# Joining two norms before a mix: the second norm's factor moved to the gate, and the mixed sums kept as two f16 halves

## The chip, the core and the metric

The kernel runs on one core of a Trainium2 chip, in one launch. The metric is the device time of that launch in microseconds (us). The core has TensorE (PE: matmuls and, apart from them, weight loads PEld), VectorE (DVE), ScalarE (ACT), GpSimd (POOL) and SyncE (SP, which here only issues DMAs). The engines run side by side and wait for one another through counting semaphores. PSUM is the memory into which PE writes, SBUF the other one on the chip.

## What is computed

Two layers run on a tensor x of 384 x 384 tokens with 128 channels. The stages that the change touches belong to layer 0:

```python
xn = _layernorm(_gn(x), ln1_g, ln1_b)            # group norm, then a norm over channels
a1, a2, b1, b2 = jnp.split(xn @ W_proj, 4, axis=-1)
g  = sigmoid(xn @ W_gate)
a, b = sigmoid(a1) * a2, sigmoid(b1) * b2
ab = jnp.einsum('bikc,bjkc->bijc', a, b)         # the "mix", channel by channel
x1 = x + g * (_layernorm(ab, ln2_g, ln2_b) @ W_ab)
# layer 1, on _gn(x1): two projections, a second mix, and x1 added to it
```

Numbers that PE multiplies are held as two f16 halves, high and low; a product is three matmuls: high x high, high x low, low x high.

## The kernel before

Five stages follow each other, each a block of its own with a barrier of all engines between: weights and statistics (`prepare_weights`, `stats0`), the first projection (`project0`), the first mix (`mix`, L695, with `residual=None`), the join (`join0`, L896), and then the second projection and the second mix.

**First mix.** For each of 128 channels PE multiplies 384 x 384 by 384 x 384: 27 matmuls of 384 columns into three PSUM banks (L802 to L804), with two sets of banks in turn. ACT copies each bank to `o` in f32 (L819) and counts `evacuated`; then it squares the whole of `o` (L823), DVE adds `o` to S1 (L846) and POOL adds the squares to S2 (L835). SP stores `o` to `ab_sum` once `evacuated` says so (L774). The channels come in 16 chunks of eight. The operands of a chunk (eight pieces of 1152 KB, in two buffers) are loaded by the same SP in the same program order (L760): two pieces at the chunk's first and second channel, one at each of the next four, so each load stands behind the wait for the channel before it. After the last channel DVE works out the factor r = 1/sqrt(var + eps) of the second norm from S1 and S2, splits it into halves and SP stores it (L783).

**Join.** 96 tiles of 1536 tokens. SP keeps six tiles in flight: x, the sums `ab`, three rows of the first norm's factor r1 and two of the second's, r2. The row tiles are zeroed first by twelve memsets of DVE (L1112, L1113), and every load waits for all of them. PE spreads the rows over the partitions (L1019, L1021), DVE writes the normed values yn = (x + t) * r1 (L1129) and zn = ab * r2 (L1132), ACT rounds both to their high halves (L1069), POOL forms both low halves (L1104), PE multiplies by the gate's and by W_ab's halves (L1032 to L1034), ACT takes the sigmoid (L1075), DVE multiplies the value by it (L1140, with `v2`, the product of the norm's bias and W_ab) and adds x over the whole tile (L1148, with a running sum). ACT squares the result (L1082) for the next norm, and SP stores it. PE and DVE norm two tiles ahead of the one that they finish, and ACT and POOL split one tile ahead. Each engine's order is the order in which it is written in `step`.

Of the kernel before, what the change touches and what calls it, by code (L numbers as in the profile page):

```python
# [23 lines left out]
F32 = mybir.dt.float32  # L24
# [5 lines left out]
C = 128  # L30
# [37 lines left out]
def prepare_weights(nc, p, io):  # L68

    with ExitStack() as ctx:  # L70
# [7 lines left out]
        b1_bc = sb("b1_bc", [C, C], F32)  # L78
        psw = ctx.enter_context(nc.psum_tensor("psw", [C, 512], F32))
# [5 lines left out]
        with nc.Block() as block:  # L85
            @block.sync
            def _(sp):
                for dst, src in ((w_proj, io["W_proj"]), (w_gate, io["W_gate"]), (w_ab, io["W_ab"]),
                                 (vec, io["ln_vectors"]), (center, io["centering"]),
                                 (p.wa_t, io["WaT"]), (p.wb_t, io["WbT"]),  # L90
                                 (p.ident, io["identity"]),
# [5 lines left out]
            def _(dve):  # L97
                step = chained(dve, dve_step)
                dve.wait_ge(loaded, 16 * 11)
                step(dve.memset(p.ones[:, :], 1.0))  # L100
                step(dve.memset(p.half_ones[:, :], 1.0 / 64))
                step(dve.memset(p.s_rows[:, :], 0.0))
# [14 lines left out]
                step(dve.tensor_scalar(b1_bc[:, :], p.ones[:, :], vec[:, 1:2], None, ALU.mult))  # L117
                dve.sem_inc(ready, 1)
# [6 lines left out]
                step(dve.tensor_scalar(p.v2[:, :], psv[:, 1:2], WS, None, ALU.mult))  # L125
# [6 lines left out]
            def _(pe):  # L132
# [7 lines left out]
                pe.matmul(psv[:, 1:2], lhsT=w_ab[:, :], rhs=vec[:, 3:4], start=True, stop=True).then_inc(product, 1)  # L140
# [3 lines left out]
def stats0(nc, p, io):  # L144
# [8 lines left out]
    with ExitStack() as ctx:  # L153
# [32 lines left out]
        s3 = sb("s3", [C, 4], F16)  # L186
# [35 lines left out]
        with nc.Block() as block:  # L222
            @block.sync
            def _(sp):
# [33 lines left out]
                for row, half in enumerate((0, 1, 0)):  # L258
                    sp.dma_start(p.r1_rows[row].rearrange("(t p) k -> p t k", p=128),
                                 halves[:, half, :].rearrange("p (t k) -> p t k", t=KT)).then_inc(stored, 16)  # L260
# [47 lines left out]
            def _(pe):  # L308
# [36 lines left out]
                pe.transpose(psH[0:4, :], s3[:, :], p.ident16[:, :]).then_inc(prod, 1)  # L345
# [3 lines left out]
            def _(dve):  # L349
# [114 lines left out]
                step(dve.tensor_copy(s3[:, 0:1], p.st0[:, 0:1]))  # L464
                step(dve.tensor_copy(s3[:, 1:2], p.st0[:, 0:1]))
                step(dve.tensor_tensor(s3[:, 2:3], p.st0[:, 0:1], s3[:, 0:1], ALU.subtract))
                step(dve.memset(s3[:, 3:4], 0.0))
# [23 lines left out]
                step(dve.tensor_copy(p.s_rows[0:4, :], psH[0:4, :]))  # L491
# [3 lines left out]
def project0(nc, p, io):  # L495
# [6 lines left out]
    with ExitStack() as ctx:  # L502
# [30 lines left out]
        r1_of = p.r1_rows.rearrange("h (g m u) k -> u h g m k", m=QB, u=QT)  # L533
# [161 lines left out]
def mix(nc, p, name, out, residual):  # L695
# [8 lines left out]
    with ExitStack() as ctx:  # L704
# [4 lines left out]
        o = [sb(f"o{k}", [128, KT, N], F32) for k in range(OR)]  # L709
# [6 lines left out]
        out_v = out.rearrange("c (t p) j -> c p t j", p=128)  # L716
        sums = residual is None
        if sums:
# [3 lines left out]
            halves = sb("halves", [128, 2, ROW], F16)  # L722
            sq_ready = p.sem(f"{name}_sq_ready")
# [23 lines left out]
        with nc.Block() as block:  # L747
            @block.sync
            def _(sp):
# [17 lines left out]
                def body(i, more):  # L767
                    for n in range(BODY):
# [5 lines left out]
                        sp.dma_start(out_v[i * BODY + n], o[n % OR][:, :, :]).then_inc(stored[n % OR], 16)  # L774
# [755 lines left out]
```

## Time and profile before

| | |
|---|---|
| median of 3 runs | 4387.75 us (4383.96 to 4388.45) |
| the profiled execution | 4385.91 us, of which its span is 4384.1 us |
| first mix, first to last matmul | 574.3 us |
| from there to the first instruction of the join | 28.5 us |
| start of the join to the first sum x1 of a tile | 36.2 us |
| of that, from the first normed value (2038.04) | 19.2 us |
| first to last x1 (95 tiles) | 743.0 us, 7.82 us each |
| busy over the span | PE 86%, DVE 64%, ACT 59%, POOL 55% |

The span is what the trace covers. A start time and a duration of the timeline are read together: on DVE, ACT and PE the next instruction may start some 0.08 us before the one before it has ended, so the distance of two starts (here: the pitch) is what an instruction takes of the engine's time, and its duration is what an instruction that needs its result has to wait for.

### The profile page before, as it was taken

The numbers are of one execution on the slowest core, as the hardware profiler recorded it, in microseconds if no ns is written. First come the engines' busy times: TensorE is split into PE (matmuls) and PEld (weight loads), VectorE is DVE, ScalarE is ACT, GpSimd is POOL, SyncE is SP. The second block draws the span as 40 slices with busy tenths as digits, with TensorE's granted clock in tenths as the row PEclk, the third lists the DMA queues.
The fourth block names the chain that finished last, engine by engine and source line by source line (L and its number), as shares of the span: only waits on it lengthen the run. The fifth ranks groups of instructions, "written<-read, shape, count | busy, mean of one in ns | idle before, by whom it ended". The sixth has DMA issues, their size and how long they took to land. (4 is left out here: it accounts for less than half of the span.)

```text
span 4384.1 us, 77814 instructions
## 1 busy us (share of the span) xinstructions
PE 3750.8 (86%) x26789; PEld 2915.8 (67%) x26789; DVE 2803.3 (64%) x4010; ACT 2597.9 (59%) x3593; POOL 2412.5 (55%) x1223
## 2 busy tenths in 40 slices
PE   6995999999996999994777777579999996788787
PEld 3555888888885888882222222368888885676676
DVE  7985777777774323236999999878878862222222
ACT  6874777777774555554777787555666641222222
POOL 1114666666663555554888888699998940000000
PEclk9997999999998999997999999889999998899899
DMA  7765889898896999994888888599999989999998
GB/s 248 275 230 193 292 298 314 288 316 296 286 319 225 381 392 390 398 370 187 304 303 301 303 301 302 174 259 302 303 307 303 307 237 395 404 406 404 406 404 335
DMA packets 1106100, 1365.97 MB, mean 312 GB/s; under 512 B 25754, under 2 KB 964052, under 8 KB 1099828
## 3 DMA queue, kind: packets, MB, share of 16 engines
q1 hardware_dynamic: 1105972, 1364.25, 88.7%
q8 instruction: 82, 1.34, 0.1%
q14 instruction: 46, 0.38, 0.0%
HBM read 833.59 MB, written 530.55 MB: 311 GB/s over the span
## 5 line engine op out<-in xcount | busy, mean ns | idle before, releaser
L802 PE MATMUL mix_bank<-mix_pb,mix_pa 128*128 128x384 f16 x2304 | 767.6, 333 | 218.2 <-DMA mix_pa<-a_parts 217.3
L803 PE MATMUL mix_bank<-mix_pb,mix_pa 128*128 128x384 f16 x2304 | 765.6, 332 | 0.0
L804 PE MATMUL mix_bank<-mix_pb,mix_pa 128*128 128x384 f16 x2304 | 764.4, 332 | 0.0
L633 PE MATMUL zset<-const_rows,pj_rt 128*128 128x256 f16 x2304 | 628.7, 273 | 44.8 <-POOL pj_yl L612 44.8
L635 PE MATMUL zset<-wh,pj_yh 128*128 128x256 f16 x2304 | 628.6, 273 | 0.0
L637 PE MATMUL zset<-wh,pj_yl 128*128 128x256 f16 x2304 | 628.6, 273 | 0.0
L636 PE MATMUL zset<-wl,pj_yh 128*128 128x256 f16 x2304 | 628.6, 273 | 0.0
L687 DVE SCALAR_TENSOR_TENSOR zset<-zset,pj_sig 128x512 f32<-128x512 f32 x576 | 401.8, 699 | 267.8 <-ACT pj_sig L659 267.8
L891 DVE SCALAR_TENSOR_TENSOR mix_o<-mix_bank,mix_res 128x384 f32<-128x384 f32 x384 | 206.4, 555 | 563.4 <-PE mix_bank L804 403.7
L802 PEld LDWEIGHTS mix_bank<-mix_pb,mix_pa 128*128 128x128 f16 x2304 | 332.0, 144 | 281.5 <-issue 233.3
L876 ACT ACTIVATE mix_res<-mix_res,mix_st 128x1152 f32<-128x1152 f32 x128 | 173.1, 1352 | 577.5 <-DMA mix_res<-x 577.5
L612 POOL TENSOR_TENSOR pj_yl<-x_rows,pj_yh 128x512 f16<-128x512 f32 x288 | 333.3, 1157 | 315.6 <-ACT pj_yh L647 315.6
L835 POOL TENSOR_TENSOR mix_S<-mix_S,mix_sq 128x1152 f32<-128x1152 f32 x128 | 339.2, 2650 | 264.7 <-ACT mix_sq L823 264.7
L659 ACT ACTIVATE pj_sig<-zset 128x512 f32<-128x512 f32 x576 | 342.8, 597 | 218.9 <-PE zset L637 180.5
L846 DVE TENSOR_TENSOR mix_S<-mix_S,mix_o 128x1152 f32<-128x1152 f32 x128 | 173.8, 1358 | 427.3 <-ACT mix_o L819 427.3
L1104 POOL TENSOR_TENSOR join_yl<-join_yn,join_yh 128x1536 f16<-128x1536 f32 x96 | 360.3, 3753 | 142.9 <-ACT join_yh L1069 142.9
L1374 ACT ACTIVATE sq_stage<-sqbank 128x512 f16<-128x512 f32 x576 | 326.3, 596 | 183.8 <-PE sqbank L1328 182.5
L1339 POOL COPY sq_yth<-sq_yh 128x1024 f16<-128x1024 f16 x144 | 394.2, 2737 | 63.1 <-ACT sq_yh L1361 31.6
L1403 DVE TENSOR_TENSOR sq_stage<-sqbank,sq_stage 128x512 f16<-128x512 f32 x576 | 363.8, 679 | 58.4 <-ACT sq_stage L1374 57.6
L605 POOL TENSOR_TENSOR x_rows<-x_rows,r_rows 128x512 f32<-128x512 f32 x288 | 365.1, 1268 | 57.8 <-POOLq L222 57.8
L804 PEld LDWEIGHTS mix_bank<-mix_pb,mix_pa 128*128 128x128 f16 x2304 | 332.5, 144 | 54.6 <-issue 9.1
L803 PEld LDWEIGHTS mix_bank<-mix_pb,mix_pa 128*128 128x128 f16 x2304 | 332.2, 144 | 52.4 <-issue 9.9
(226 smaller groups left out, 9767.0 us busy)
## 6 DMA issues: line engine op xcount, KB each, us to landing
mix_pb<-b_parts SPq DMA_DIRECT2D x128, 1152.0 KB, 10.8
mix_pa<-a_parts SPq DMA_DIRECT2D x128, 1152.0 KB, 13.0
x_rows<-in_x SPq DMA_DIRECT2D x24, 3072.0 KB, 14.0
r_rows<-r_full SPq DMA_DIRECT2D x24, 3072.0 KB, 18.4
a_parts<-pj_stage_a SPq DMA_DIRECT2D x72, 1024.0 KB, 5.0
b_parts<-pj_stage_b SPq DMA_DIRECT2D x72, 1024.0 KB, 8.0
ab_sum<-mix_o SPq DMA_DIRECT2D x128, 576.0 KB, 9.7
join_x<-in_x SPq DMA_DIRECT2D x96, 768.0 KB
```

Source lines behind the costliest of these rows:

```text
L605: pool.tensor_tensor(at, at, r[k][:, t:t + QT, kt * 128:(kt + 1) * 128], ALU.mult).then_inc(normed, 1)
L633: pe.matmul(dst, lhsT=rt[k][:, t0 // QT, kt * 128:(kt + 1) * 128], rhs=p.const_rows[:, u, w], start=True, stop=False)
L635: pe.matmul(dst, lhsT=hi, rhs=p.wh[:, w], start=False, stop=False)
L636: pe.matmul(dst, lhsT=hi, rhs=p.wl[:, w], start=False, stop=False)
L637: last = pe.matmul(dst, lhsT=lo, rhs=p.wh[:, w], start=False, stop=True)
L687: dve.scalar_tensor_tensor(out=value, in0=value, scalar=1.0 / WS, in1=sig[:, n % 4, :, :], op0=ALU.mult, op1=ALU.mult).then_inc(prod_done, 1)
L802: pe.matmul(dst, lhsT=a_hi, rhs=b_hi, start=(kt == 0), stop=False)
L803: pe.matmul(dst, lhsT=a_hi, rhs=b_lo, start=False, stop=False)
L804: last = pe.matmul(dst, lhsT=a_lo, rhs=b_hi, start=False, stop=(kt == KT - 1))
L1104: pool.tensor_tensor(dst[k % 2][:, :], src[k % 2][:, :], h[k % 2][:, :], ALU.subtract).then_inc(lo, 1)
L1339: pool.tensor_copy(yth[k][:, :, at], yh[u % YR][:, :, :].rearrange("p r j -> p j r"))
L1403: dve.tensor_tensor(half_of(s, r, 1, m), bank_of(n, r), half_of(s, r, 0, m), ALU.subtract).then_inc(v_lo, 1)
```

## The change

In words:

- **First mix.** `o` holds two f16 halves instead of one f32 number, of the same size. ACT copies each bank to the high half and squares it straight from PSUM, bank by bank. DVE makes the low half from the bank and the high half, and adds the bank to S1: six instructions of 384 columns for each channel instead of one of 1152. `evacuated` is now counted by DVE, behind its last addition.
- **Mix's end.** DVE also forms var * r = sqrt(var + eps), as halves, and five rows instead of two are stored.
- **Join.** (ab * r2) @ W_ab + v2 is now r2 * (ab @ W_ab + v2 * sqrt(var + eps)). PE multiplies the loaded halves of `ab` as they are, with one more matmul for the v2 term (`v2_rows` times the rows of sqrt(var + eps)); the sigmoid is multiplied by r2 first. So zn, its rounding and its low half are gone. A tile is 4 rows of 384 tokens (1536, as before) and its work runs row by row. In the excerpt u counts the rows of a tile and n all rows. All eight rows of factors come in one load from `norm_rows`, and with them six memsets instead of twelve; the loads of x and `ab` wait for no memset, those of the rows for one each.
- **Last addition.** x is added by POOL, over the whole tile, without a sum. The running sum is now one of the gated products (the mean of x1 follows from it).
- **Weights.** One more small input, two more broadcasts, and five small DVE instructions for `v2_rows` instead of one; `s_rows` is one full transpose, so its memset is gone.

```diff
 def mix ...
             act.wait_ge(stored[n % OR], (i * (BODY // OR) + n // OR + 1) * 16)
-            act.wait_ge(s1_added, i * BODY + n + 1)
+            act.wait_ge(s2_added, i * BODY + n + 1)
             for t in range(KT):
                 act.wait_ge(mixed, i * (BODY * KT) + n * KT + t + 1)
-                last = act.activation(o[n % OR][:, t, :], bank[n % 2][t][:, 0:N], ACT.Copy)
-            last.then_inc(evacuated, 1)
-            act.wait_ge(evacuated, i * BODY + n + 3)
-            act.wait_ge(s2_added, i * BODY + n + 1)
-            act.activation(sq[n % 2][:, :], flat(o[n % OR]), ACT.Square).then_inc(sq_ready, 1)
+                act.activation(o[n % OR][:, t, 0, :], bank[n % 2][t][:, 0:N], ACT.Copy)
+                act.activation(sq[n % 2][:, t * N:(t + 1) * N], bank[n % 2][t][:, 0:N],
+                               ACT.Square).then_inc(rounded, 1)
...
-            dve.wait_ge(evacuated, i * BODY + n + 3)
-            dve.tensor_tensor(S1[:, :], S1[:, :], flat(o[n % OR]), ALU.add).then_inc(s1_added, 1)
-            dve.wait_ge(s1_added, i * BODY + n + 3)
+            for t in range(KT):
+                at = slice(t * N, (t + 1) * N)
+                dve.wait_ge(rounded, i * (BODY * KT) + n * KT + t + 1)
+                dve.tensor_tensor(o[n % OR][:, t, 1, :], bank[n % 2][t][:, 0:N], o[n % OR][:, t, 0, :],
+                                  ALU.subtract)
+                dve.wait_ge(s1_added, i * (BODY * KT) + n * KT + t + 1)
+                last = dve.tensor_tensor(S1[:, at], bank[n % 2][t][:, 0:N], S1[:, at], ALU.add)
+                last.then_inc(s1_added, 1)
+            dve.wait_ge(s1_added, i * (BODY * KT) + (n + 1) * KT + KT)
+            dve.sem_inc(evacuated, 1)
...
-        step(dve.tensor_copy(halves[:, 0, :], S2[:, :]))
-        step(dve.tensor_tensor(halves[:, 1, :], S2[:, :], halves[:, 0, :], ALU.subtract))
+        step(dve.tensor_tensor(S1[:, :], S2[:, :], sq[1][:, :], ALU.mult))
+        for q, whole in enumerate((S2, S1)):
+            step(dve.tensor_copy(halves[:, q, 0, :], whole[:, :]))
+            step(dve.tensor_tensor(halves[:, q, 1, :], whole[:, :], halves[:, q, 0, :], ALU.subtract))
 def join0 ...
@@ tensor engine
+    def products(i, k, u):
+        t, h = RING * i + k, k % 2
+        n = t * ROWS + u
+        if u == 0:
+            pe.wait_ge(lo, t + 1)
+        pe.wait_ge(gated, n + 1)
+        dst = psz[u % 2][:, 0:N]
+        pe.matmul(dst, lhsT=p.gh[:, :], rhs=yh[h][:, u, :], start=True, stop=False)
+        pe.matmul(dst, lhsT=p.gh[:, :], rhs=yl[h][:, u, :], start=False, stop=False)
+        pe.matmul(dst, lhsT=p.gl[:, :], rhs=yh[h][:, u, :], start=False, stop=True).then_inc(gate_arg, 1)
+        pe.wait_ge(scaled, n + 1)
+        pe.matmul(psq[u % 2][:, 0:N], lhsT=p.pick2[:, :], rhs=rows[k][:, u, :],
+                  start=True, stop=True).then_inc(spread2, 1)
+        pe.wait_ge(mul, n + 1)
+        dst = psu[u % 2][:, 0:N]
+        pe.matmul(dst, lhsT=p.v2_rows[:, :], rhs=rows[k][:, u, :], start=True, stop=False)
+        pe.matmul(dst, lhsT=p.ah[:, :], rhs=ab[k][:, u, 0, :], start=False, stop=False)
+        pe.matmul(dst, lhsT=p.ah[:, :], rhs=ab[k][:, u, 1, :], start=False, stop=False)
+        pe.matmul(dst, lhsT=p.al[:, :], rhs=ab[k][:, u, 0, :], start=False, stop=True).then_inc(value, 1)
...
@@ scalar engine
+    def step(i, k, t):
+        for u in range(ROWS):
+            gates(i, k, u)
+            if u == 0 and exists(t, 1):
+                rounded(*ahead(i, k, 1))
+        if exists(t, -1):
+            squares(*ahead(i, k, -1))
...
@@ gpsimd
+    def finish(i, k):
+        pool.wait_ge(stored[h], (i * (RING // 2) + k // 2 + 1) * 16)
+        pool.wait_ge(squared, t + 1)
+        pool.wait_ge(mul, (t + 1) * ROWS + 2)
+        pool.tensor_tensor(flat(x1[h]), flat(gate[h]), flat(x[k]), ALU.add).then_inc(done, 1)
+    def step(i, k, t):
+        if exists(t, 1):
+            residue(*ahead(i, k, 1))
+        finish(i, k)
...
@@ vector engine
+    def scale_gate(i, k, u):
+        dve.wait_ge(gated, n + 3)
+        dve.wait_ge(spread2, n + 1)
+        dve.tensor_tensor(gate[h][:, u, :], psq[u % 2][:, 0:N], gate[h][:, u, :], ALU.mult).then_inc(scaled, 1)
+    def times_gate(i, k, u):
+        dve.wait_ge(value, n + 1)
+        dve.wait_ge(scaled, n + 3)
+        dve.scalar_tensor_tensor(out=gate[h][:, u, :], in0=psu[u % 2][:, 0:N], scalar=1.0 / WS,
+                                 in1=gate[h][:, u, :], op0=ALU.mult, op1=ALU.mult,
+                                 accum_out=sum_u[:, bass.ds(n, 1)]).then_inc(mul, 1)
```

On DVE, in the loop over tiles of the join, before: the end of a tile (`psr`: spread factors, `psz`: products; REGISTER_ALU and ISA rows work out addresses and counts).

```order
L1129 SCALAR_TENSOR_TENSOR join_yn1<-join_x3,st0,psr2 128x512 [waits join_r_spread]
L1131 REGISTER_ALU
L1132 TENSOR_TENSOR join_zn1<-join_ab3,psr3 128x512 [waits join_r_spread]
L1138 REGISTER_ALU
L1139 REGISTER_ALU [waits join_gated]
L1140 SCALAR_TENSOR_TENSOR join_gate1<-psz3,v2,join_gate1 128x512 [waits join_products]
L1145 REGISTER_ALU
L1148 ISA [waits join_squared,join_stored1,join_times_gate]
L1148 SCALAR_TENSOR_TENSOR join_x11,join_sum_x1<-join_gate1,join_x1 128x1536
```

The same place now, where two rows of a tile end and the next tile begins (`psq`: r2 spread, `psu`: the value):

```order
L1165 REGISTER_ALU
L1167 TENSOR_TENSOR join_gate0<-psq1,join_gate0 128x384 [waits join_r2_spread,join_gated]
L1173 ISA [waits join_gate_scaled,join_value]
L1173 SCALAR_TENSOR_TENSOR join_gate0,join_sum_u<-psu1,join_gate0 128x384
L1159 ISA [waits join_lo,join_loaded3]
L1160 SCALAR_TENSOR_TENSOR join_yn1<-join_x3,st0,psr0 128x384 [waits join_r1_spread]
L1165 ISA
L1166 REGISTER_ALU [waits join_gated]
L1167 TENSOR_TENSOR join_gate1<-psq0,join_gate1 128x384 [waits join_r2_spread]
L1173 ISA [waits join_gate_scaled,join_value]
L1173 SCALAR_TENSOR_TENSOR join_gate1,join_sum_u<-psu0,join_gate1 128x384
```

The product of the sigmoid with r2 (L1167) and the product with the value (L1173) stand one behind the other, and the second waits for the first; the addition over the tile has left DVE.

On POOL, in the same loop, before:

```order
L1104 TENSOR_TENSOR join_yl0<-join_yn0,join_yh0 128x1536 [waits join_hi]
L1103 REGISTER_ALU
L1104 TENSOR_TENSOR join_zl0<-join_zn0,join_zh0 128x1536 [waits join_hi]
L1103 ISA
L1104 TENSOR_TENSOR join_yl1<-join_yn1,join_yh1 128x1536 [waits join_hi]
```

and now:

```order
L1124 TENSOR_TENSOR join_yl0<-join_yn0,join_yh0 128x1536 [waits join_hi]
L1130 ISA [waits join_squared,join_stored1]
L1131 TENSOR_TENSOR join_x11<-join_gate1,join_x1 128x1536 [waits join_times_gate]
L1123 REGISTER_ALU
L1124 TENSOR_TENSOR join_yl1<-join_yn1,join_yh1 128x1536 [waits join_hi]
L1128 ISA
L1130 ISA [waits join_squared,join_stored0]
L1131 TENSOR_TENSOR join_x10<-join_gate0,join_x2 128x1536 [waits join_times_gate]
```

Every second instruction of POOL, which made the low half of zn, is now the addition of a tile (L1131), and it stands between two low halves of yn: a tile's low half comes behind the addition of the tile two before it.

On DVE in the first mix, now, for one channel (before, one row stood there, the addition of 1152 columns):

```order
L858 TENSOR_TENSOR mix0_o0<-mix0_bank0_0,mix0_o0 128x384 [waits mix0__rounded]
L861 TENSOR_TENSOR mix0_S1<-mix0_bank0_0,mix0_S1 128x384 [waits mix0__s1_added]
L857 REGISTER_ALU
L858 TENSOR_TENSOR mix0_o0<-mix0_bank0_1,mix0_o0 128x384 [waits mix0__rounded]
L861 TENSOR_TENSOR mix0_S1<-mix0_bank0_1,mix0_S1 128x384 [waits mix0__s1_added]
L857 REGISTER_ALU
L858 TENSOR_TENSOR mix0_o0<-mix0_bank0_2,mix0_o0 128x384 [waits mix0__rounded]
L861 TENSOR_TENSOR mix0_S1<-mix0_bank0_2,mix0_S1 128x384 [waits mix0__s1_added]
L863 REGISTER_ALU
```

The store of the channel, and with it the loads behind that store on SP, wait for the last of these.

## Rows read from the trace of the kernel before

**Rows 1.** Busy time by stretch: mix, its end, join; columns in the first line.
```profile
core 0: us, PE busy (x) PEld busy (x) DVE busy (x) ACT busy (x) POOL busy (x), PEclk, DMA share, GB/s
1418.20:1992.50 574.30, 566.17 (x3456) 494.71 (x3456) 172.49 (x127) 324.36 (x510) 336.33 (x127) 1.00 0.99 376
1992.50:2020.98 28.48, 0.16 (x2) 0.00 (x0) 19.90 (x13) 4.10 (x4) 2.92 (x2) 0.60 0.12 41
2057.22:2800.25 743.03, 562.79 (x2264) 215.00 (x2262) 713.85 (x1034) 588.58 (x662) 642.30 (x188) 0.94 0.78 293
```

**Rows 2.** The join's addition L1148: count, min/median/max ns, first and last start; waits.
```profile
L1148 DVE SCALAR_TENSOR_TENSOR join_x<-join_gate,join_x x96: 1757/1759/4220, 2057.2 to 2800.2; 128x1536 f32<-128x1536 f32 x96
...
  DVE join_gate L1140: 16.4, 56
```

**Rows 3.** Timeline of DVE in the join: start us, us, instruction.
```profile
2409.85 0.74 DVE L1140 SCALAR_TENSOR_TENSOR join_gate<-psz,v,join_gate 128x512 f32<-128x512 f32 x1
2410.73 1.76 DVE L1148 SCALAR_TENSOR_TENSOR join_x<-join_gate,join_x 128x1536 f32<-128x1536 f32 x1
...
2412.41 0.74 DVE L1129 SCALAR_TENSOR_TENSOR join_yn<-join_x,st,psr 128x512 f32<-128x512 f32 x1
2413.07 0.68 DVE L1132 TENSOR_TENSOR join_zn<-join_ab,psr 128x512 f32<-128x512 f32 x1
2413.67 0.74 DVE L1140 SCALAR_TENSOR_TENSOR join_gate<-psz,v,join_gate 128x512 f32<-128x512 f32 x1
```

**Rows 4.** POOL's two-input instructions by line: count, min/median/max ns, first and last.
```profile
L1104 POOL TENSOR_TENSOR join_yl<-join_yn,join_yh x96: 3100/3941/4199, 2043.5 to 2788.0; 128x1536 f16<-128x1536 f32 x96
L1104 POOL TENSOR_TENSOR join_zl<-join_zn,join_zh x96: 3087/3107/3121, 2046.6 to 2792.2; 128x1536 f16<-128x1536 f32 x96
...
L835 POOL TENSOR_TENSOR mix_S<-mix_S,mix_sq x128: 2609/2650/2664, 1426.0 to 1994.5; 128x1152 f32<-128x1152 f32 x128
```

**Rows 5.** DVE and ACT instructions by line: count, min/median/max ns.
```profile
L891 DVE SCALAR_TENSOR_TENSOR mix_o<-mix_bank,mix_res x384: 545/557/560, 3645.8 to 4380.1; 128x384 f32<-128x384 f32 x192
...
L1075 ACT ACTIVATE join_gate<-psz,vg x288: 672/687/689, 2051.3 to 2798.7; 128x512 f32<-128x512 f32 x144
...
L1069 ACT ACTIVATE join_yh<-join_yn x96: 1469/1483/1487, 2042.0 to 2786.5; 128x1536 f16<-128x1536 f32 x96
...
L819 ACT ACTIVATE mix_o<-mix_bank x384: 463/492/497, 1421.3 to 1992.7; 128x384 f32<-128x384 f32 x192
```

**Rows 6.** Timeline: PE at half clock; PE following its releaser on POOL.
```profile
2405.26 0.63 PE L1032 MATMUL psz<-join_yh,gh 128*128 128x512 f16 x1
...
2407.58 3.10 POOL L1104 TENSOR_TENSOR join_zl<-join_zn,join_zh 128x1536 f16<-128x1536 f32 x1
...
2410.82 0.39 PE L1032 MATMUL psz<-join_yh,gh 128*128 128x512 f16 x1 [0.77 <-POOL join_zl L1104]
```

**Rows 7.** First mix: waits (us, times, longest); a chunk's start on PE and SP; windows.
```profile
PE mix_bank L802 <- DMA mix_pa<-a_parts: 44.3, 11, 37.1
...
1562.60 0.38 PE L802 MATMUL mix_bank<-mix_pb,mix_pa 128*128 128x384 f16 x1 [0.27 <-DMA mix_pa<-a_parts]
...
1563.85 1.22 SPq L760 DMA_DIRECT2D mix_pb<-b_parts  x2
...
1526.00:1528.00 2.00, 1.80 (x12) 1.33 (x10) 0.63 (x1) 1.12 (x2) 0.96 (x1) 1.00 0.94 353
1564.00:1566.00 2.00, 2.00 (x14) 1.76 (x13) 0.25 (x1) 0.77 (x3) 1.79 (x1) 1.00 1.10 390
```

**Rows 8.** Timeline of the mix's end and the join's start (DVE, SP, PE).
```profile
2015.10 0.76 DVE L863 CAST mix_halves<-mix_S 128x1152 f16<-128x1152 f32 x1
2015.89 1.36 DVE L864 TENSOR_TENSOR mix_halves<-mix_S,mix_halves 128x1152 f16<-128x1152 f32 x1
...
2017.34 0.90 SPq L783 DMA_DIRECT2D r_rows<-mix_halves  x2
...
2030.59 0.36 SPq L986 DMA_DIRECT2D join_x<-in_x  x1
```

More of the change, by code:

```diff
@@ L78, in prepare_weights @@
         b1_bc = sb("b1_bc", [C, C], F32)
+        b2_bc = sb("b2_bc", [C, C], F32)
+        picks = sb("picks", [C, 4], F32)
+        v2_half = [sb(f"v2_half{k}", [C, C], F32) for k in range(2)]
         psw = ctx.enter_context(nc.psum_tensor("psw", [C, 512], F32))
@@ L463, in _ @@
                 dve.sem_inc(col_ready, 1)
[L464 to L467, printed above, removed]
+                step(dve.memset(s3[:, :], 0.0))
+                for row in (5, 6):
+                    step(dve.tensor_copy(s3[:, row:row + 1], p.st0[:, 0:1]))
+                step(dve.tensor_tensor(s3[:, 7:8], p.st0[:, 0:1], s3[:, 5:6], ALU.subtract))
                 dve.sem_inc(col_ready, 1)
@@ L708, in mix @@
         OR = 4
-        o = [sb(f"o{k}", [128, KT, N], F32) for k in range(OR)]
+        sums = residual is None
+        o = [sb(f"o{k}", [128, KT, 2, N] if sums else [128, KT, N], F16 if sums else F32) for k in range(OR)]
         bank = [[ctx.enter_context(nc.psum_tensor(f"{name}bank{k}_{t}", [128, 512], F32)) for t in range(KT)]
@@ L809, in _ @@
                 def _(act):
-                    act.sem_inc(evacuated, 2)
                     for k in range(OR):
@@ L1111, in _ @@
                 for k in range(RING):
-                    dve.memset(r1[k][:, :], 0.0)
-                    last = dve.memset(r2[k][:, :], 0.0)
-                last.then_inc(rows_zeroed, 1)
-                dve.memset(ones2[:, :], 1.0).then_inc(ones_set, 1)
-                dve.sem_inc(normed, NORM0)
-                dve.sem_inc(mul, MUL0)
+                    dve.memset(rows[k][:, :, :], 0.0).then_inc(rows_zeroed, 1)
+                dve.sem_inc(normed, 2)
+                dve.sem_inc(scaled, 2)
+                dve.sem_inc(mul, 2)
                 dve.sem_inc(stored[0], 16)
@@ L1122, in norm @@
                     t, h = RING * i + k, k % 2
+                    n = t * ROWS + u
                     if u == 0:
-                        dve.wait_ge(loaded[k], (i + 1) * 64)
-                        dve.wait_ge(lo, t * 2 + (LO0 - 2))
-                    bank = 2 * ((NS * k + u) % 2)
-                    dve.wait_ge(spread, t * (2 * NS) + (2 * u + 1))
-                    dve.scalar_tensor_tensor(out=yn[h][:, cut(u)], in0=x[k][:, cut(u)], scalar=p.st0[:, 2:3],
-                                             in1=psr[bank][:, :], op0=ALU.add, op1=ALU.mult).then_inc(normed, 1)
@@ new lines, in norm @@
+                        if not (isinstance(t, int) and t < 2):
+                            dve.wait_ge(lo, t - 1)
+                    dve.wait_ge(spread1, n + 1)
+                    dve.scalar_tensor_tensor(out=yn[h][:, u, :], in0=x[k][:, u, :], scalar=p.st0[:, 2:3],
+                                             in1=psr[u % 2][:, 0:N], op0=ALU.add, op1=ALU.mult).then_inc(normed, 1)
+                def scale_gate(i, k, u):
+                    n, h = (RING * i + k) * ROWS + u, k % 2
+                    dve.wait_ge(gated, n + 3)
+                    dve.wait_ge(spread2, n + 1)
+                    dve.tensor_tensor(gate[h][:, u, :], psq[u % 2][:, 0:N], gate[h][:, u, :], ALU.mult).then_inc(scaled, 1)
```

283 lines of the change are left out of this document (127 added, 156 removed).

## The prediction

> **What bounds the kernel now.** I read the stages first, from the busy times by stretch [rows 1], since the change touches three of them and nothing behind the join. In the first mix PE is busy for 566 of 574 us: it is PE's stage, but the DMA engines are busy for 99% of it too, so there are two bounds almost level. Between mix and join DVE is busy for 19.9 of 28.5 us and PE not at all. In the join DVE is busy for 714 of 743 us, POOL for 642, PE for 563, and the DMA engines for 78%: this is DVE's stage. The timeline confirms it [rows 3]. A tile takes 7.82 us (the first to the last addition, 95 tiles in 743.0 us [rows 1, 2]), and DVE's pitches add up to nearly that: 0.66 us for L1129, 0.60 for L1132, 0.66 for L1140, three times each, make 5.76; the addition L1148 has 1.68 (2410.73 to 2412.41). Before it stands a dependent step: L1140 lasts 0.74 and the addition starts 0.14 us after its end (the distance of the two starts is 0.88, not 0.66), and in 56 tiles the gap is 0.29 [rows 2, 3]. With 0.3 for that the sum is 7.74, 0.08 short of what is measured; I carry the 0.08 over.
>
> **Join, DVE's part.** An instruction of 384 columns costs less than one of 512 by 128 columns. L1148 and L1129 differ by 1024 columns and 1.02 us [rows 3], so 128 columns are 0.13 us: pitches of 0.53 (norm), 0.47 (product with r2) and 0.48 (product with the value; L891, of the same form, lasts 0.557 [rows 5]). The second product needs the first, and its running sum needs an address worked out in the loop, just as L1148's did: so 0.54 duration + 0.14 gap = 0.68 instead of 0.47. A row is 0.53 + 0.68 + 0.48 = 1.69 us, a tile of four 6.8 us. If DVE alone decided, a tile would save 1.0 us.
>
> **Join, POOL's part.** POOL keeps one low half per tile and gets the addition. A low half takes 3.10 us when nothing is in its way [rows 4]. The addition reads and writes f32; the nearest row is L835, 2.65 us for 1152 columns [rows 4], so at most 3.53 for 1536; the bound from below is the 3.1 of the f16 result. I take 3.5, since L835 has the same types. 6.6 us of work do not bound a tile by themselves. But the order ties them to the chain: the addition of tile t-1 waits for that tile's last product, the low half of tile t+1 stands behind it, and the gate of tile t+1 needs that low half. From the last product of tile t-1: 0.1 to wake, 3.5 addition, 3.1 low half, 0.14 to PE [rows 6], three matmuls 0.66 (at 0.16 a matmul, as in the mix, 574.3 us for 3456 [rows 1], the last with 0.33 duration), 0.1 + 0.57 for the sigmoid (0.687 for 512 columns, 0.11 less [rows 5]), 0.1 to DVE: 8.27 us. Then the row's two products 1.16; 0.2 for the second sigmoid, which stands behind the rounding copy of 1.48 us on ACT [rows 5]; three more rows 5.07; and 0.08 to the end of the last: 14.8 us for two tiles, 7.39 each. With the 0.08 carried over: **7.47 us a tile**, against 7.82: 95 x 0.35 = **-33 us**. Not known are the addition (3.1 to 3.53: 0.2 us a tile) and each hop (0.05 to 0.3): 7.25 to 7.7 a tile.
>
> What hides the rest: PE has 36 matmuls x 0.16 = 5.8 us (24 of 512, 5.1, before), ACT 1.4 + 1.6 + 4 x 0.5 = 5.0 us. The loads of a tile are as many bytes as before; at 78% and 7.82 us they fill 6.1 us of a tile, below 7.47. A tile's buffers come free after POOL's addition, half a tile later than now, with six in flight; if that cover were gone it would show as waits of PE for rows.
>
> **Join, its start and end.** The first load is issued at 2030.59, while DVE began its memsets at 2020.98 [rows 1, 8]; without the wait it goes at once, and the rows' first load one memset later, behind two issues anyway: **-9.7 us**. What was late next is the data itself, which took as long as before. To the first sum of a tile there were 19.2 us from the first normed value (to 2057.2 [rows 2]); now one rounding copy and one low half stand in that chain instead of two each, but a row-wise gate of four rows and the second sigmoid's delay follow: 2.2 + 1.6 + 3.2 + 1.1 (PE at half clock) + 0.8 + 1.2 + 0.8 + 5.1 = 16.0, **-3 us**. At the end POOL's addition (3.5) takes the place of DVE's (1.76): **+1.8 us**.
>
> **First mix, the matmuls.** ACT needs 2 x 0.49 us per bank [rows 5] and PE 1.46 for one, DVE 2 x 0.5: each keeps up. But `evacuated` comes later. Before: the last bank's copy, 0.5 us after PE. Now: copy and square 0.9, then DVE's subtraction 0.5 and addition 0.56, and hops: 2.1, so 1.6 us later. PE itself uses the other banks for 4.4 us meanwhile. SP however loads behind that wait, at the start of a chunk above all: at 1562.60 PE began a chunk and the next chunk's first loads went out at 1563.85 [rows 7]. Now they go 1.6 us later, in 15 chunks: at most **+24 us**, if each of them leaves the DMA engines idle. If stores are still queued, nothing: in 1564 to 1566 the share is 1.10, in 1526 to 1528 it fell to 0.94 [rows 7]. PE waits for loads 7.2 us beyond the first (44.3 - 37.1 [rows 7]), so a loss of the DMA engines does reach it. I take a third, **+8 us**; one of the two chunk starts shows a queue.
>
> **End of the mix.** The last squares end some 0.7 us earlier (after the last copy one bank is left to square, not three). DVE gets a product 1.4, a cast 0.79 and a subtraction 1.4 (pitches of L863 and L864 [rows 8]); three more stores at 0.45 us an issue (0.90 for two [rows 8]) and 0.1 for their bytes: -0.7 + 3.6 + 1.4 = **+4.3 us**, all on the path, as PE stands still there [rows 1].
>
> **Weights and statistics.** One more load issue 0.45, six more DVE instructions of 128 columns at 0.3 (0.557 less 256 columns): **+2.3 us**, in a stage in which nothing hides them.
>
> Sum: -33.3 - 9.7 - 3 + 1.8 + 8 + 4.3 + 2.3 = -29.6 us. Against the profiled execution, 4385.9: 4356.3. The median of the runs is 1.8 above that execution: **4358 us**.
>
> **A rule against it.** L1148 takes DVE 1.76 us, and POOL needs 3.5 for it by L835 [rows 3, 4]: the step moves to the slower engine, and pays only since DVE is the bound. With the addition left on DVE a tile would be 6.8 + 1.68 + 0.3 = 8.8 us. The Trainium skill's page "GPSIMD Engine Reference", in Engine selection, advises VectorE for elementwise additions, as GpSimd is about 2 times slower with two inputs; followed here, that gives the 8.8 and a slower kernel.
>
> **Rivals.**
> *DVE alone bounds the join*, 6.8 + 0.08 a tile: 4302 us. It needs the low half never to be late; the order on POOL speaks against it. Chance 0.08.
> *The mix pays in full*, 24 us instead of 8, or the join's first loads gain nothing because something else holds them: 4368 to 4374. The saturated DMA engines speak for it. Chance 0.15.
> *PE at half clock bounds the join.* The granted clock is 0.94 over the join [rows 1], so it is at 1.2 GHz for 12% of the time, when a matmul of 512 lasts 0.63 instead of 0.39 us [rows 6]. A tile is then 24 x 0.43 = 10.2 us of PE now and 36 x 0.32 = 11.5 after. The stretch in the rows lies at a tile's start (2405.26), which is on the new chain. If all 12% counted, a tile would be 1 / (0.88 / 7.39 + 0.12 / 11.5) = 7.75, which gives 4385; above 14% of the time at half clock it is slower than before, and at 25% a tile is 8.1 us, 4418. For it: less slack than now. Against it: a busier PE (5.8 of 7.5 us instead of 5.1 of 7.8) with shorter gaps. Chance 0.15, slower in half of it.
> *POOL is held up by DVE.* The low half of yn takes 3.94 us in the median, and up to 4.2, where L1148 runs beside it; that of zn 3.09 to 3.12, beside instructions fed from PSUM [rows 4]. If both of POOL's instructions were held up by 0.85, a tile would be 8.3 us, 4437. But no DVE instruction of the new loop has two SBUF inputs. The Trainium skill's page "SBUF — State Buffer", in Who interferes with whom, says that only a DVE instruction with two SBUF inputs, or in a two-port mode, contends with GpSimd; by that rule, too, this case falls away. Chance 0.06.
> *The forecast*, 7.25 to 7.7 a tile: 4337 to 4380. Chance 0.56.
>
> **How the numbers follow.** 0.2% of 4388 is 8.8 us, about what a measurement can tell from no change: faster is below 4379. The forecast lies there nearly whole (0.51), DVE's case (0.08) and the mix's mostly (0.11): 0.70. Slower, above 4396.5: half of the clock's case, POOL's, and a little of the mix's with a bad join: 0.15. Between: 0.15. The range 4325 to 4400 leaves out DVE's case, the upper half of the clock's and POOL's: 0.2.
>
> **What would show it.** Right: tiles 7.4 to 7.5 us apart in the join; PE's wait for the tile's low half about 2 us a tile, from POOL; POOL busy 6.6 us a tile with low halves at 3.10 and additions at 3.5; DVE waiting for the first sigmoid of each tile, and 0.68 between the two products; the first load at the join's first instruction; in the mix 15 waits for loads of 0.5 to 1.5 us. Wrong: additions of 4 us on POOL; a granted clock below 0.92 in the join; DVE without waits; matmuls of the mix spread over 590 us or more.

## The result, and where the time went

The kernel after runs in 4361.32 us (median of 4 runs, 4359.01 to 4370.04), against 4388.1 us (4383.96 to 4393.46) for the one before on the same chip: ratio 0.9944, with a 95% interval of 0.9931 to 0.9956. It is 27 us faster. The forecast was 4358, its range 4325 to 4400. The execution that was profiled took 4370.04 us, the slowest of the four, and its span is 4368.3. So I profiled the unchanged kernel a second time (`again`, below): span 4355.4, median 4357.15, ratio 0.9936 [0.9922, 0.9949].

Both profiles, cut at the same events as the one of before, give where the time went (us; each column but the forecast is the difference to the profile of before, span 4384.1):

| stretch | forecast | first profile | second profile |
|---|---|---|---|
| start to the mix's first matmul (before: 1418.2) | +2.3 | +3.9 | +6.1 |
| first mix, first to last matmul (before: 574.1) | +8 | +20.9 | +17.6 |
| last matmul to the join's first load (before: 38.2) | -5.4 | -4.2 | -4.1 |
| first load to the first addition (before: 26.6) | -3 | -0.8 | -0.7 |
| 95 tiles of the join (before: 743.0) | -33.3 | -44.9 | -44.9 |
| last addition to the end (before: 1583.9) | +1.8 | +9.3 | -2.6 |
| sum | -29.6 | -15.8 | -28.6 |

The last row holds a projection and a mix that the change does not touch; they differ by 12 us between two profiles of the same code. The end of the join itself is 1.9 us longer in the first profile (last addition 2775.1, the next stage's first ACT instruction 2798.67; before 21.7 us). What the change did is in the rows above it: two terms are well off, and nearly cancel. The first mix lost 18 to 21 us, the join gained 45.

Busy time by stretch, kernel after, in the columns of [rows 1]: the mix and the join.

```profile
1422.10:2017.40 595.30, 573.86 (x3456) 495.74 (x3456) 390.98 (x766) 334.48 (x766) 337.44 (x127) 0.98 0.97 363
2077.00:2775.10 698.10, 569.32 (x3403) 324.96 (x3401) 598.47 (x1512) 477.40 (x663) 616.33 (x190) 1.00 0.85 313
```

The join first. DVE is busy for 598 of 698 us (714 of 743 before), POOL for 616, and the granted clock is 1.00, where it was 0.94. Instructions by line (count, min/median/max ns, first and last start), answering to [rows 2, 4 and 5]:

```profile
L1131 POOL TENSOR_TENSOR join_x<-join_gate,join_x x96: 3415/3455/3472, 2077.0 to 2775.1; 128x1536 f32<-128x1536 f32 x96
...
L1124 POOL TENSOR_TENSOR join_yl<-join_yn,join_yh x96: 3090/3108/3131, 2062.4 to 2765.3; 128x1536 f16<-128x1536 f32 x96
...
L1096 ACT ACTIVATE join_gate<-psz,vg x384: 568/580/583, 2068.3 to 2773.0; 128x384 f32<-128x384 f32 x192
```

The 96 additions start over 698.1 us: 7.35 us a tile, where I had 7.47. POOL's two instructions have nearly no spread. The low half, 3.94 us in the median before, is 3.11 everywhere: nothing holds it up now.

Timeline of DVE inside a tile, to be laid beside [rows 3]:

```profile
2400.54 0.56 DVE L1173 SCALAR_TENSOR_TENSOR join_gate<-psu,join_gate 128x384 f32<-128x384 f32 x1 [0.21 <-DVE join_gate L1167]
2401.02 0.08 DVE L1173 DVE_READ_ACCUMULATOR join_gate<-psu,join_gate  x1
2401.02 0.61 DVE L1160 SCALAR_TENSOR_TENSOR join_yn<-join_x,st,psr 128x384 f32<-128x384 f32 x1
2401.55 0.55 DVE L1167 TENSOR_TENSOR join_gate<-psq,join_gate 128x384 f32<-128x384 f32 x1
2402.31 0.56 DVE L1173 SCALAR_TENSOR_TENSOR join_gate<-psu,join_gate 128x384 f32<-128x384 f32 x1 [0.21 <-DVE join_gate L1167]
2402.79 0.08 DVE L1173 DVE_READ_ACCUMULATOR join_gate<-psu,join_gate  x1
2402.79 0.61 DVE L1160 SCALAR_TENSOR_TENSOR join_yn<-join_x,st,psr 128x384 f32<-128x384 f32 x1
```

A row takes 1.77 us (2401.02 to 2402.79), where I had 1.69: 0.53 for the norm as forecast, 0.76 from one product to the next instead of 0.68. Where no row waits for the gate, four rows are 7.07 us. That is DVE's own bound, and the tile stands 0.28 above it. The waits say what fills the 0.28 (engine, line, releaser: us in total, times, longest):

```profile
PE psz L1044 <- POOL join_yl L1124: 127.5, 94, 2.1
...
POOL join_x L1131 <- DVE join_gate L1173: 85.3, 95, 3.5
...
DVE join_gate L1167 <- ACT join_gate L1096: 22.0, 51, 1.7
```

PE waits for POOL's low half in nearly every tile, 1.4 us each on average; POOL's addition waits for DVE in every tile; DVE waits for the sigmoid in 51, every second one. That is the loop of two tiles from the prediction: addition, low half, gate, DVE, addition. Two of its signs came out smaller than I had written: PE's wait about 2 us a tile, and DVE's in each tile.

Then the first mix. Two rows of the waits up to the join, answering to [rows 7] (the first wait, 37.1 us before and 38.4 us now, is in the total):

```profile
PE mix_bank L814 <- DMA mix_pa<-a_parts: 59.9, 14, 38.4
...
PEld mix_bank L814 <- DVEq L864: 14.5, 5, 3.2
```

The second row belongs to the weight loads at starts of chunks. It names DVE's count `evacuated`, but PE needs that only of two channels before, which was long done; at every start with a wait the chunk's last load lands 0.12 to 0.13 us before PE goes on. So it is the loads. A chunk's start on the timeline:

```profile
1570.41 0.33 PE L816 MATMUL mix_bank<-mix_pb,mix_pa 128*128 128x384 f16 x1
...
1571.16 0.48 ACT L831 ACTIVATE mix_sq<-mix_bank 128x384 f32<-128x384 f32 x1
1571.68 0.56 DVE L858 TENSOR_TENSOR mix_o<-mix_bank,mix_o 128x384 f16<-128x384 f32 x1 [0.44 <-ACT mix_sq L831]
...
1572.15 0.55 DVE L861 TENSOR_TENSOR mix_S<-mix_bank,mix_S 128x384 f32<-128x384 f32 x1
1572.92 0.37 SPq L786 DMA_DIRECT2D ab_sum<-mix_o  x1
1573.26 0.38 PE L814 MATMUL mix_bank<-mix_pb,mix_pa 128*128 128x384 f16 x1 [2.52 <-DMA mix_pa<-a_parts]
...
1573.74 1.53 SPq L771 DMA_DIRECT2D mix_pb<-b_parts  x2
...
1574.30 0.53 PE L816 MATMUL mix_bank<-mix_pb,mix_pa 128*128 128x384 f16 x1
```

PE ends the old chunk at 1570.74 and the next loads go out at 1573.74: 3.0 us. In [rows 7] it was 1562.33 (1562.60 less a wait of 0.27) to 1563.85: 1.5 us. Every second chunk has 2.8 and 1.3 instead. The delay of 1.5 us is the 1.6 that I had worked out. PE waits for loads 21.5 us beyond the first wait (59.9 - 38.4), against 7.2: +14.3. And its matmuls fill 573.9 us instead of 566.2: +7.7. That part I had not thought of. After the wait of 2.52 us at 1573.26 the matmuls last 0.53 instead of 0.33 us, and the granted clock in 1574 to 1576 is 0.50, which is 1.2 GHz. It is the same behind four of PE's five longest waits (2.2 to 2.9 us), 41 matmuls in all, which at 0.16 us more each are 6.6 of the 7.7 us; behind the fifth, 2.40 us at 1684.80, they last 0.33. The rest is at the mix's start, where 16 matmuls run at half clock instead of 9.

### The profile page after: what moved, and what is told of

It reads as the page before. It is cut to its first block and busy times, and to the rows that moved or that the text cites. A ratio compares the mean times of both kernels' runs of the same rounds, so it can differ in the third digit from the quotient of the medians.

```text
span 4368.3 us, 81930 instructions
## 1 busy us (share of the span) xinstructions
PE 3770.7 (86%) x27941; PEld 3031.9 (69%) x27941; DVE 2903.4 (66%) x5131; ACT 2491.6 (57%) x3849; POOL 2384.4 (55%) x1223
## 5 line engine op out<-in xcount | busy, mean ns | idle before, releaser
L1131 POOL TENSOR_TENSOR join_x<-join_gate,join_x 128x1536 f32<-128x1536 f32 x96 | 331.7, 3455 | 85.3 <-DVE join_gate L1173 85.3
L858 DVE TENSOR_TENSOR mix_o<-mix_bank,mix_o 128x384 f16<-128x384 f32 x384 | 214.1, 557 | 229.9 <-ACT mix_sq L831 229.9
```

## The experiments

The theory for the mix is that it is the time at which loads go out (L), against one in which the DMA engines need longer for each byte since the stores are f16 halves (B). For the join it is the chain through POOL (P), against DVE's own work (D). The expectations also call L theory 1 or A, and B theory 2 or B; their theory 3 is that PE or the evacuation sets the pace.

**again**: the kernel after, no edit.

> The changed kernel once more, unchanged, to put bounds on what one profile shows. Ratio to the kernel before 0.993 to 0.996. In the trace: join tiles 7.30 to 7.40 us apart (7.348 in the first profile; I had forecast 7.47), the first mix's matmuls spread over 590 to 600 us (595.3), the stretch from the join's end to the last instruction 1562 to 1570 us. If the mix's loss were chance and not the change's, it would come out nearer to the 574.3 of the kernel before.

Ratio 0.9936 [0.9922, 0.9949]; tiles 7.35; mix 591.7 us. In all six profiles with this mix unchanged it takes 590.5 to 595.0 us, so its loss is 16 to 21 us and no accident of one profile.

**loads_by_mixed**: in the first mix, two load pieces earlier (chunk 1's ahead of the loop; no longer at the start of channel 0).

```
+ if sums and (more or m < CH) and m % CH == 0:      # m = n + 1
+     sp.wait_ge(mixed, i * (BODY * KT) + m * KT)
+     for piece in PIECES[0]:
+         load(2 * i + 1 + m // CH, 1 - (m // CH) % 2, piece)
  sp.wait_ge(evacuated, i * BODY + n + 3)
```

> The changed kernel, but in the first mix the first two load pieces of a chunk wait for PE's last matmul on that buffer and not for the evacuation of the channel before. Theory 1 (the loads at chunk starts go out late, since the evacuation is now ACT's copy and square and DVE's subtraction and sum): the waits of PE at chunk starts go away, the first mix falls from 595 to about 575 us, and the kernel from 4361 to about 4341 us. Theory 2 (the DMA engines are busy for 98% of 595 us, so the transfers themselves take longer since the stores went from f32 to two f16 halves): the mix stays at 583 us or more, the kernel at 4350 to 4361 us. Theory 3 (PE or the evacuation sets the pace): no change at all.

Mix 589.3 us, kernel 4355.39 us, 0.9931 [0.9918, 0.9945]: not to be told from `again`. As I had put it, theory L missed, and B looked right. The timeline of SP showed a gap in the experiment, though:

```profile
1571.87 1.76 SPq L771 DMA_DIRECT2D mix_pb<-b_parts  x2
1573.87 6.53 SPq L794 DMA_DIRECT2D ab_sum<-mix_o  x2
1580.62 1.45 SPq L771 DMA_DIRECT2D mix_pb<-b_parts  x2
```

The first two pieces went out early, the next two 8.75 us later, since they still stood behind the evacuation of the new chunk's first channel. Two pieces are 2.36 MB, 5.8 us at 410 GB/s, the rate of the fullest stretches of the mix.

**before_late**: the kernel before, with only SP's wait moved.

```
- sp.wait_ge(evacuated, i * BODY + n + 3)
+ sp.wait_ge(sq_ready, i * BODY + n + 1)       # in the first mix
```

> The kernel before, with nothing changed but that SyncE waits, in the first mix, for the channel's squares and not for its copies: loads and stores go out about 1.3 us later, with the f32 stores, the copies and the sums as they were. Theory 1: the first mix gets longer by 10 to 20 us (15 chunk starts of 1.3 us, 19.5 at most, less 4 where a queue covers them), the kernel goes to 4398 to 4408 us. Theory 2 and 3: within 3 us of the kernel before, as neither the transfers nor PE's work change.

4391.21 us, ratio 1.0015 [1.0006, 1.0024]: slower, by 6 us. The mix takes 582.3 us, +8.2, with a wait at each of 15 chunk starts:

```profile
PE mix_bank L805 <- DMA mix_pa<-a_parts: 14.9, 14, 1.9
```

B does not explain this, as its stores are f32. PE's matmuls fill 567.1 us (566.2 before): waits of up to 1.9 us, and no half clock behind them. I had expected 10 to 20 us. The loads go out 2.5 and 2.7 us after PE's last matmul of a chunk, in turn, where it was 1.3 and 1.5: 1.2 later. So a delay of 15 x 1.2 = 18 us cost 8.2 us, less than half of it.

**both_mixes**: the edit of `loads_by_mixed` in both mixes.

> The changed kernel with the first two load pieces of a chunk released by PE's last matmul in both mixes, the first and the last. In the last mix the evacuation is still DVE's one instruction per bank, about 0.6 us after PE, so little is to be had: by theory 1 some 0.6 us in 15 chunks, 5 to 9 us; the first mix as in the run before it. Kernel about 4335 us by theory 1, 4350 to 4361 by theory 2.

4357.29 us, 0.9937 [0.9924, 0.9951]: no gain in the last mix, where I had expected 5 to 9 us.

**pieces_early** and **before_early**: the same edit of the first mix in the kernels after and before.

```
- PIECES = ((0, 1), (2, 3), (4,), (5,), (6,), (7,), (), ())
+ PIECES = ((0, 1), (2, 3), (4, 5), (6, 7), (), (), (), ())
```

> The changed kernel, with the first mix's load pieces issued two a channel in the first four channels of a chunk (the last one in channel 3, not 5). The run with only the first two pieces earlier took just 2.4 us off the first mix, so the first piece does not decide. Theory A (the last piece decides: it goes out at 5 channels of 4.38 us, plus the evacuation's lag, plus issues, and lands 12 us later, at 36 to 36.5 us of a chunk whose matmuls take 35.1): here it goes out 8.8 us earlier, the stalls of PE go away, the first mix falls from 592 to 565 to 575 us, the kernel from 4357 to about 4335. Theory B (the DMA engines' own time per byte is longer with the stores in f16): the order of the pieces changes nothing, the mix stays above 585 us, the kernel at 4350 or more.

> The kernel before, with the same earlier load pieces in the first mix. Theory A: its last piece goes out 0.5 us after PE and not 2.1, so it lands just in time; only the 7 us of waits that its mix has can be had: mix 566 to 570 us, kernel about 4380 us (ratio 0.998 to 1.000); both mixes are then within 3 us of each other. Theory B: the mix of the changed kernel with early pieces stays some 17 us longer than this one.

The kernel before gains: 4378.48 us, 0.9973 [0.9964, 0.9982], mix 563.9 us, no wait for loads but the first; a chunk then takes PE's own 35.1 us. The kernel after loses: 4378.14 us, 0.9974 [0.9964, 0.9984], 13 to 17 us slower than unedited by the ratios, mix 608.1 us. `before_early` came out as L had it (566 to 570 us, about 4380). In `pieces_early` both theories missed: L had promised 565 to 575 us, B no change. Two stretches of 2 us, soon after a chunk's switch at 1495.50, in `pieces_early`:

```profile
1500.00:1502.00 2.00, 2.00 (x14) 1.77 (x13) 1.84 (x4) 2.00 (x7) 0.26 (x1) 1.00 0.72 268
1502.00:1504.00 2.00, 1.21 (x8) 0.80 (x7) 1.35 (x4) 1.96 (x6) 2.00 (x1) 1.00 0.04 13
```

and waits of its mix:

```profile
ACT mix_o L831 <- DMA ab_sum<-mix_o: 133.3, 40, 5.1
...
PE mix_bank L815 <- DMA mix_pa<-a_parts: 25.4, 14, 2.4
...
PE mix_bank L815 <- DVEq L865: 9.7, 12, 0.9
```

The DMA engines stand idle (share 0.04), while PE waits for the evacuation: ACT had waited for a store that stood behind the loads, so the channel was evacuated late, so SP's wait for it ended late, and the next loads behind it: they go out 7.3 to 8.8 us after PE's last matmul at every switch but the first. The loads do not lack speed, they lack a start. Where the kernel before stays clear of that loop I can only say from its waits (ACT for stores 51.5 us, 22 times); no run separates it.

**four_first**: the edit of `loads_by_mixed`, with four pieces released by PE's last matmul.

```
- PIECES = ((0, 1), (2, 3), (4,), (5,), (6,), (7,), (), ())
+ PIECES = ((0, 1, 2, 3), (4,), (5,), (6,), (7,), (), (), ())   # first mix
```

> The changed kernel with four load pieces of a chunk, not two, released by PE's last matmul on the buffer, and the other four one a channel behind. Eight pieces stay eight. Reading so far: a chunk can be loaded only from the moment the buffer is free, and its 9.4 MB with the stores of its channels (4.7 MB) are 34.5 us at the 410 GB/s that the full queue moves, against 35.1 us of matmuls; so each us between PE's end of a chunk and a filled queue lengthens the chunk. With two early pieces (5.8 us of transfers) the next two came 8.7 us later, and the queue ran low in between. Theory A, in this form: four early pieces are 11.5 us of transfers and bridge that gap; the stalls go, the mix is 565 to 577 us, the kernel about 4338 us. Theory B (the transfers themselves cost more with the f16 stores: 407 GB/s instead of 410 in the full stretches, and more where they mix): 585 us or more, the kernel at 4350 or more.

4341.59 us (4337.28 to 4344.3), 0.9891 [0.9876, 0.9906]. The mix:

```profile
1423.50:1997.90 574.40, 569.98 (x3456) 493.90 (x3456) 384.57 (x765) 327.34 (x766) 337.57 (x127) 0.99 0.99 376
```

and its wait for loads:

```profile
PE mix_bank L823 <- DMA mix_pa<-a_parts: 38.5, 1, 38.5
```

574.4 us, as in the kernel before, at the same 376 GB/s and the same DMA share of 0.99, with the f16 stores, ACT's and DVE's work as in the kernel after. One wait for loads is left, the first. So B is out: with the f16 stores the DMA engines move as much, and an earlier start wins back as much as the mix had lost. Not all is as before, though:

```profile
ACT mix_o L839 <- DMA ab_sum<-mix_o: 74.0, 28, 4.6
...
PE mix_bank L823 <- DVEq L873: 4.4, 13, 0.6
```

PE has 4.4 us of waits for the evacuation, which itself waits for stores, where the kernel before had 7.2 us of waits for loads. No run gives the kernel before this same edit, so it is not shown that the loads' start was all of the loss. `before_late` shows it for 8.2 us. The other 0.3 us of delay at each chunk start (4.5 us at most) and the half clock behind the long waits (6.6 us in the first profile) would bring that near the 16 to 21 us; this sum is an estimate.

**reorder**: POOL's two instructions swapped, a third gate buffer.

```
  residue(*ahead(i, k, 1))
- finish(i, k)
+ finish(*ahead(i, k, -1))            # POOL: low half of t+1, then addition of t-1
- act.wait_ge(done, RING * i + k + 1)
+ act.wait_ge(done, RING * i + k)     # gate[k % 3] for gate[h]; squares(t-2) after gate 1
```

> The changed kernel, with GpSimd's two instructions in the other order in the join (the low half of tile t+1 ahead of the addition of tile t-1), a third gate buffer for that, and ScalarE's squares one tile later. Theory P (the chain through GpSimd's addition and low half sets the tile, 7.35 us): the chain is cut, DVE alone decides. In the changed kernel's trace DVE's rows follow each other at 1.77 us when nothing is late, 7.07 us for four, and the other stages stay: tile 7.07, kernel 27 us faster than the changed one, about 4331 us. Theory D (DVE's own work already sets the tile, the waits seen are small change): tile stays above 7.3, kernel within 5 us of the changed one.

4330.95 us (4329.78 to 4335.46), 0.987 [0.9855, 0.9885]. The additions:

```profile
L1132 POOL TENSOR_TENSOR join_x<-join_gate,join_x x96: 3414/3452/3485, 2075.5 to 2740.4; 128x1536 f32<-128x1536 f32 x96
```

and what DVE waits for:

```profile
DVE join_gate L1176 <- DVE join_gate L1170: 69.6, 336, 0.2
...
DVE join_gate L1170 <- ACT join_gate L1096: 2.2, 2, 1.6
```

Tiles of 7.00 us (664.9 / 95); DVE's wait for the sigmoid went from 22.0 to 2.2 us, PE's for the low half is gone from the list. The chain through POOL was the bound, and DVE is next, as expected (7.07).

**short_add**: POOL adds one row of four (`x1[h][:, 0:1, :]`) and leaves out the other three.

> The changed kernel with GpSimd adding one row of four of each tile and leaving out the other three (x1 is zeroed once at the join's start, about 3 us more there). The addition falls from 3.46 to about 0.9 us. Theory P: 7.07 us a tile, the join 27 us shorter, as with the other order on GpSimd, the kernel about 4333 us. Theory D: tile above 7.3 us. A tile below 7.0 would speak for contention between GpSimd and DVE on top.

4327.29 us, 0.9857 [0.9842, 0.9872]. The addition takes 1.00 us, a tile 7.06 (2075.7 to 2746.0). A shorter addition and another order end at nearly the same value, that of DVE's four rows, so the bound left is DVE's.

**add_on_dve**: the addition back on DVE.

```
+ dve.tensor_tensor(flat(x1[h]), flat(gate[h]), flat(x[k]), ALU.add).then_inc(done, 1)
- pool.tensor_tensor(flat(x1[h]), flat(gate[h]), flat(x[k]), ALU.add).then_inc(done, 1)
```

> The changed kernel with the tile's addition of the input on VectorE, at the end of a tile's step, as in the kernel before, and GpSimd with the low half alone: the one move of the change that takes work off VectorE, undone. VectorE's rows follow each other at 1.77 us when nothing is late, 7.07 a tile; with the addition at 1.7 us and 0.3 for the step before it: 9.0 to 9.1 us a tile (8.8 was my estimate before the changed kernel's trace), 95 x 1.7 = 160 us longer than the changed kernel, about 4517 us, 130 us slower than the kernel before. If the addition found room in VectorE's waits (0.28 us a tile and the 0.2 behind each first product), it would be nearer to 8.6 us a tile, 4475 us. The low half beside an addition with two SBUF inputs should take up to 4 us instead of 3.11, as it did before.

4504.67 us, 1.0266 [1.025, 1.0281]: 2.7% slower than before.

```profile
L1165 DVE TENSOR_TENSOR join_x<-join_gate,join_x x96: 1757/1758/1759, 2074.7 to 2916.5; 128x1536 f32<-128x1536 f32 x96
...
L1122 POOL TENSOR_TENSOR join_yl<-join_yn,join_yh x96: 3094/4453/4508, 2060.8 to 2903.9; 128x1536 f16<-128x1536 f32 x96
```

A tile takes 8.86 us. The prediction said 8.8 and was close by luck: its rows were too short (6.8 for 7.07), and the step before the addition too long (0.3; what 7.07 and the addition's pitch of 1.67 leave is 0.12). The expectation, 9.0 to 9.1, had that same 0.3. The low half on POOL goes from 3.11 to 4.45 us beside DVE's addition, more than the 4 us that I had written.

**reorder_four**: `reorder` and `four_first` together.

> Both edits together: GpSimd's other order in the join, with a third gate buffer (tile 7.0 us, 26 us off the kernel in the run with it alone) and the first mix with four early pieces. If the two act in different stages and do not meet, their gains add: by theory A 4331 - 20 = about 4311 us, by theory B 4325 to 4331.

4310.85 us (4309.43 to 4316.15), 0.9826 [0.9813, 0.9839]: the fastest version. Mix 574.4, tile 7.00. The gains add, as expected (4311).

**rows_wait**: the join's first load behind all six memsets.

```
+ sp.wait_ge(rows_zeroed, RING)
  for k in range(RING):
-     load_sums(k, k)
-     sp.wait_ge(rows_zeroed, k + 1)
-     load_rows(k, k)
+     load(k, k)
```

> The changed kernel, but SyncE waits, as in the kernel before, for all memsets before the join's first load. There are six of them now (4.7 us) where there were twelve (9.6 us). If the first loads are on the path, the first norm comes 4.7 to 5 us later than in the changed kernel (7.2 us after the join's start, 17.1 before), the kernel goes from 4359 to about 4364 us, and the rest of the 9.85 us gained there is due to the fewer memsets, not to the shorter wait. If something else holds the first tile (a copy, a matmul), it stays within 1 us.

4363.11 us, 0.9935 [0.9922, 0.9949]: in the total it can't be told from the kernel after, its mix being 4 us shorter than in the first profile of that. The trace shows it: PE's first wait in the join is 45.22 us instead of 40.37, so +4.9. Of the 9.85 us at the join's start half is thus the wait, half the six memsets that no longer exist (4.74 us for six).

## Where the prediction held and where not

**The join's tile: mechanism right, size 0.12 us too high.** Chain and order were as drawn, and `reorder` and `short_add` both cut it. The terms: low half 3.11 for 3.1, addition 3.455 for 3.5, sigmoid 0.58 for 0.57, but a row 1.77 for 1.69. The chain alone had given 7.39, and 7.35 was measured, partly by luck, as two parts of it were off in opposite directions. From the end of one tile's last product to the first product behind the next gate the trace has 7.98 us (2401.10 to 2409.08) where I had 8.27, for the rest of the two tiles 6.70 where I had 6.51. The wrong step is the 0.08 that I carried over from the sum of DVE's pitches before. It had come up in a tile that DVE sets, and had no place in one that the chain sets. With the 0.04 by which the chain was too long it is 12 us over 95 tiles.

**DVE alone, the rival at 4302**, was priced too low: DVE's bound is 7.0 to 7.07, not 6.84 to 6.88. In its stead stands 4331, which `reorder` reached.

**The first mix: the term that was mis-sized.** The later `evacuated` (1.6 forecast, 1.5 measured) and the bound of 24 held; the third of it that I took, 8 us, did not: 18 to 21 us were measured. I had read one of two chunk starts as covered by a queue. But a share of 1.10 of the DMA engines at 1564 only says that transfers are in flight, not that the next two pieces bridge the time to those behind them. PE and DMA stood almost level, and nearly every chunk start paid: 13 of 15 have a wait, of 0.3 to 2.9 us, where I had expected 0.5 to 1.5. That is 14.3 us more of waits, or 1 us a chunk, where I had taken 0.5. The other 7 us are PE's matmuls at half clock, nearly all behind waits of 2.2 to 2.9 us, and no term of mine had the clock in it there. A sign that I had named for being wrong, matmuls spread over 590 us or more, did appear.

**The join's start** (-9.85 for -9.7) and its end (+1.9 for +1.8) held. **The fill** did not: -0.8 for -3. "What was late next is the data itself, which took as long as before" was right, yet left out of the sum: PE takes tile 2's first row ahead of tile 0's products, and that row's data comes late:

```profile
2062.18 0.82 PE L1033 MATMUL psr<-join_rows,s_rows 128*128 128x384 f16 x2 [2.06 <-DMA join_rows<-norm_rows]
...
2066.80 0.50 PE L1033 MATMUL psr<-join_rows,s_rows 128*128 128x384 f16 x1 [2.31 <-DMA join_rows<-norm_rows]
```

POOL's low half of tile 0 was ready at 2065.46 (2062.37 + 3.09), its products stand behind the row at 2066.80. That is 1.3 of the 2.2 us that are missing. This is read from the trace; no run tried it.

**End of the mix**: +5.7 for +4.3 up to the join's first instruction: five stores take 3.19 us to issue, not 2.25. **Weights and statistics**: +3.9 and +6.1 for +2.3.

**The clock's rival fell away**: 1.00 in the join, not under 0.94. PE is busy for 82% of it instead of 76%, and waits 1.4 us a tile for the low half. In `add_on_dve` it is busy for 77% and the clock is 0.98. (With the rival's own terms its tile was 7.72 us, not 7.75; nothing hangs on it.)

**POOL held up by DVE fell away** for the reason given: low half 3.09 to 3.13 in all 96 tiles, and 4.45 as soon as DVE adds from two SBUF inputs again. The Trainium skill's page "SBUF — State Buffer", in Who interferes with whom, says that a DVE instruction with two SBUF inputs contends with a GpSimd instruction that reads SBUF, and one with at most one SBUF input does not, outside the two-port modes. These two runs agree, with 4.45 us and 3.11.

**The rule against it** was rightly not followed. The page "GPSIMD Engine Reference" of the Trainium skill, in Engine selection, gives elementwise additions to VectorE, as GpSimd is about 2 times slower with two inputs; POOL's 3.455 against DVE's 1.758 us agrees with that. With the addition on DVE the kernel is 2.7% slower than before, since DVE is what the tile has too little of.

So the total was 3 us off, but by two misses of opposite sign, -12 in the join and +10 to +13 in the mix. The total alone would not have shown either.

## What to carry to other kernels

When two bounds lie within a few per cent of each other, as PE's 35.1 us a chunk and the DMA engines' 34.5 here (14.2 MB at 410 GB/s, an estimate), a delay in what refills the buffers is paid chunk by chunk. How much of it is paid grew with the delay: 8.2 of 18 us in `before_late`, 16 to 21 of 22.5 in the kernel after, where the clock fell too. Ask what the loads are queued behind, and tie them to what really frees the buffer. An early start must also carry enough bytes to last until the next ones go out: two pieces bought almost nothing, four bought as much as had been lost. And an instruction may be moved to an engine twice as slow if that engine has room; then look at what stands behind it in that engine's order, since swapping the two gave about as much again (26 to 30 us) as the whole change (27).

## What I had not expected of the hardware

After waits of 2.2 to 2.9 us inside an otherwise full stretch PE ran on at 1.2 GHz for ten or eleven matmuls of 384 columns, at 0.53 us instead of 0.33: behind four of the five longest waits of the first mix. Behind waits of up to 1.9 us in `before_late`, and of up to 2.1 us in the join, it did not: the granted clock was 1.00 in both. The length of the wait does not decide alone: in `pieces_early` one of 1.96 us (at 1994.04) was followed by the half clock, and one of 2.26 us (at 1497.76) was not. Two more: sending loads earlier made the kernel 13 to 17 us slower (`pieces_early`), with the DMA engines nearly idle soon after a switch of chunks (a share of 0.04 in 1502 to 1504); and POOL's low half took 43% longer beside one DVE addition of 1.76 us a tile.
